# Mamba passes with joined B, C and dt products and a reordered tail, and recurrence steps with the last gate group last

**Profiler page.** How to read it: one execution, slowest core, us unless ns; L and a number is a source line. 1 busy time by engine, 2 the same in 40 slices (tenths; PEclk the granted TensorE clock), 3 DMA queues, 4 the chain that set the end, 5 groups by cost and what they waited for, 6 DMA issues and landing times.

```text
span 3039.8 us, 117378 instructions
## 1 busy us (share of the span) xinstructions
PE 2819.4 (93%) x48252; PEld 2473.7 (81%) x48252; DVE 1870.1 (62%) x10192; ACT 1145.8 (38%) x5347; POOL 370.6 (12%) x1215
## 2 busy tenths in 40 slices
PE   6889589999999999999999999999999999539999
PEld 4555489999999999999999999999999999514443
DVE  5776647484747566565748484757566565566763
ACT  2333216262525344343526162535344353323331
POOL 3000001010101111111101010101011111042200
PEclk8988685959586867778685959586867768669999
DMA  2000700000000000000000000000000000200000
GB/s 99 1 1 1 230 2 4 2 5 2 4 2 4 3 3 3 3 4 3 4 2 4 2 4 2 4 2 4 3 3 3 3 4 2 75 1 0 7 7 14
DMA packets 26068, 39.94 MB, mean 13 GB/s; under 512 B 8129, under 2 KB 18617, under 8 KB 25273
## 3 DMA queue, kind: packets, MB, share of 16 engines
q1 hardware_dynamic: 25529, 32.42, 3.2%
HBM read 30.32 MB, written 2.10 MB: 11 GB/s over the span
## 4 chain that ended last, share of the span: by engine, by line
PE 75%; DVE 17%; issue 4%; ACT 3%; POOL 1%; DMA 0%; DVEq 0%; SPq 0%; POOLq 0%; ACTq 0%
PE ps L683 24%; PE ps L742 22%; PE ps L754 10%; PE ps L840 4%; PE ps L857 3%; PE ps L808 3%; PE ps L653 2%; DVE smB L1251 2%; DVE XsA L1251 2%; DVE hfA L1292 1%; DVE hfB L1353 1%; ACT sB L977 1%; PE ps L636 1%; PE ps L527 1%; ACT tBc L979 1%
## 5 line engine op out<-in xcount | busy, mean ns | idle before, releaser
L683 PE MATMUL ps<-hfA,wA 128*128 128x4 bf16 (+2 forms) x18432 | 574.8, 169 | 62.2 <-DVE hfA L1292 37.3
L683 PE MATMUL ps<-hfB,wB 128*128 128x4 bf16 (+2 forms) x18432 | 581.9, 169 | 38.1 <-DVE hfB L1353 34.1
L683 PEld LDWEIGHTS ps<-hfA,wA 128*128 128x128 bf16 x18432 | 532.8, 104 | 103.4 <-DVE hfA L1292 34.3
L683 PEld LDWEIGHTS ps<-hfB,wB 128*128 128x128 bf16 x18432 | 537.8, 104 | 60.7 <-DVE hfB L1353 28.6
L1413 DVE TENSOR_TENSOR sgM<-sgM,ps 128x256 f32<-128x256 f32 x352 | 148.3, 421 | 592.8 <-ACT sgM L985 592.8
L742 PE MATMUL ps<-hA,arena 128*128 128x128 f32 x3392 | 471.7, 290 | 0.0
L742 PEld LDWEIGHTS ps<-hA,arena 128*128 128x128 f32 x3392 | 441.8, 206 | 0.0
L985 ACT ACTIVATE sgM<-ps 128x256 f32<-128x256 f32 x352 | 135.2, 384 | 797.5 <-PE ps L742 797.5
L754 PE MATMUL ps<-hE,arena 128*128 128x128 f32 x2816 | 372.0, 275 | 0.0
L754 PEld LDWEIGHTS ps<-hE,arena 128*128 128x128 f32 x2816 | 342.8, 192 | 0.0
L742 PE MATMUL ps<-hW,arena 128*128 128x128 f32 x2240 | 299.8, 275 | 0.0
(11 more groups left out here) (254 smaller groups left out, 3588.6 us busy)
## 6 DMA issues: line engine op xcount, KB each, us to landing
arena<-in_rg SPq DMA_DIRECT2D x7, 640.0 KB, 7.4
arena<-in_ru SPq DMA_DIRECT2D x7, 640.0 KB, 7.9
arena<-in_rd SPq DMA_DIRECT2D x7, 640.0 KB, 8.0
arena<-in_xT SPq DMA_DIRECT2D x2, 1024.0 KB, 8.0
outT<-arena SPq DMA_DIRECT2D x8, 256.0 KB, 2.5
arena<-in_fWinT SPq DMA_DIRECT2D x1, 2040.0 KB
arena<-in_WinT SPq DMA_DIRECT2D x1, 1160.0 KB, 9.7
arena<-in_fWoutT SPq DMA_DIRECT2D x1, 1024.0 KB
```

What stands on the lines that cost most here:

```text
L683: last = mm_(y[:, m - lo, q, 0:parts], w3[:, part, k, cols[m] * P:(cols[m] + 1) * P], h3[:, 0:parts, k], start=part == 2 and m == lo and k ...
```

**Starting point.**

| what | before |
|---|---|
| median of three executions | 3034.11 us (3032.83 to 3043.35) |
| profiled execution | 3041.54 us, its span 3039.8 us |
| TensorE busy | 2819.4 us (93%) |
| VectorE busy | 1870.1 us (62%) |
| ScalarE busy | 1145.8 us (38%) |
| granted TensorE clock, mean | 0.774 |
| granted clock from 100 to 170 us (Mamba) | 0.95 |
| granted clock from 890 to 930 us (steps of A and B) | 0.57 |
| chain that ended last | PE 75%, DVE 17%, issue 4%, ACT 3% |

**Task.**

```python
# Mamba, for each of the 4 sequences (Di=512, Ns=64, 8 heads)
proj = x @ W_in.T                      # [z | x_conv | B | C | dt]
xc   = silu(causal_conv4(x_conv))
dt   = clip(softplus(dt_raw + dt_bias), 1e-4, 0.5)
cum  = cumsum(-exp(A_log) * dt)        # within a chunk
y    = (C B^T * exp(cum_i - cum_j) * mask) @ (xc * dt) + C @ state * exp(cum)
state = exp(total) * state + B^T @ (exp(total - cum) * dt * xc)
y    = y / rms(y) * silu(z)
out  = y @ W_out.T

# A, 512 steps in order
f = sigmoid([x_t, h] @ w_W + w_b); r, o = split(f)
h = o * h + (1 - o) * tanh(x_t @ wx_W + wx_b + r * (h @ wh_W + wh_b))

# B, 512 steps in order: LSTM with 256 states
i, c~, o gates from x_t @ Wk + h @ Wr;  c = (1-i') * c~ + i' * c;  h = o * tanh(c)
```

**Change tried.** Weights of B and C change places, so that B, C and dt lie in the order C, B, dt. For each chunk the transposed product gives B and dt together (72 columns, 2 products instead of 4), and one pair of products gives C and B for the whole sequence in one bank of 128 partitions instead of two pairs in two banks of 64. VectorE takes dt after the first of the four convolution taps and runs softplus between the taps; the second pair of x sigmoids and silus goes behind it. The decays of chunk 0 stand ahead of the last z gate, the last z product behind the B C products. A square root on one element goes ahead of the last y. The output product signals each half, the addition of each half waits only for its own, and the next x products wait for each half. In the recurrence steps all three parts of all groups but the last are computed first, then the three parts of the last group.

```diff
--- before.py
+++ after.py
@@ -30,7 +30,7 @@
 UN = T // P
 XM = ((2, 3), (0, 1))
 ROWB, YBANK = (2, 3, 0), (5, 1)
-OFF_X, OFF_B, OFF_C, OFF_DT = DI, 2 * DI, 2 * DI + NS, 2 * DI + 2 * NS
+OFF_X, OFF_C, OFF_B, OFF_DT = DI, 2 * DI, 2 * DI + NS, 2 * DI + 2 * NS
 DPROJ = OFF_DT + NH
 FAR = -3.0e38
 TINY = 1.2e-38
@@ -500,7 +500,7 @@
         def _(pe):
             mm_ = nc.tensor.matmul
             prime(pe, [(p_bdt, 1), (p_bc, 1), (p_xc, KI), (p_st, 1), (p_z, KI), (p_cum, 1), (p_cb, UN), (p_xt, UN),
-                       (p_y, UN), (p_yt, UN), (p_out, 1)])
+                       (p_y, UN), (p_yt, UN), (p_out, KD)])
 
 
             pe.wait_ge(d_x, 16 * (5 + KD))
@@ -519,31 +519,28 @@
             pe.wait_ge(c_set, 15)
             bdt = ps[:, 7, 0:UN * 72].rearrange("p (c n) -> p c n", c=UN)
 
-            def x_proj(g, u_ready):
+            def x_proj(g, u_ready, at):
 
                 pe.wait_ge(v_u, u_ready)
-                for m in XM[g]:
+                for i, m in enumerate(XM[g]):
+                    if g == 1:
+                        pe.wait_ge(v_x1, KD * (at - 1) + i + 1)
                     for k in range(KD):
                         last = mm_(ps[:, m], win[:, k, OFF_X + m * P:OFF_X + (m + 1) * P], uT[:, k],
                                    start=k == 0, stop=k == KD - 1)
                     last.then_inc(p_xc, 1)
 
-            x_proj(0, 2 * KD)
+            x_proj(0, 2 * KD, 1)
             for it in range(1, B + 1):
 
-                pe.wait_ge(v_x1, KD * it)
-                x_proj(1, KD * it + KD)
+                x_proj(1, KD * it + KD, it)
                 for c in range(UN):
                     for k in range(KD):
                         tk = uT[:, k, c * P:(c + 1) * P]
-                        mm_(bdt[:, c, 0:NS], tk, win[:, k, OFF_B:OFF_B + NS], start=k == 0, stop=k == KD - 1)
-                    for k in range(KD):
-                        tk = uT[:, k, c * P:(c + 1) * P]
-                        last = mm_(bdt[:, c, NS:], tk, win[:, k, OFF_DT:], start=k == 0, stop=k == KD - 1)
+                        last = mm_(bdt[:, c], tk, win[:, k, OFF_B:], start=k == 0, stop=k == KD - 1)
                 last.then_inc(p_bdt, 1)
-                for bank, off in ((4, OFF_B), (5, OFF_C)):
-                    for k in range(KD):
-                        last = mm_(ps[0:NS, bank], win[:, k, off:off + NS], uT[:, k], start=k == 0, stop=k == KD - 1)
+                for k in range(KD):
+                    last = mm_(ps[:, 4], win[:, k, OFF_C:OFF_C + 2 * NS], uT[:, k], start=k == 0, stop=k == KD - 1)
                 last.then_inc(p_bc, 1)
 
                 def z_proj(i):
@@ -587,12 +584,12 @@
                 mm_(ps[:, 7, 320:320 + UN * NH], one, lav, start=True, stop=True).then_inc(p_cum, 1)
                 z_proj(2)
                 rows(0)
-                z_proj(3)
                 pe.wait_ge(a_bc, 2 * it + 2)
                 for c in range(UN):
                     s_ = slice(c * P, (c + 1) * P)
                     last = mm_(ps[:, 6, s_], BT[:, s_], CT[:, s_], start=True, stop=True)
                 last.then_inc(p_st, 1)
+                z_proj(3)
                 turn_x(0)
                 rows(1)
                 turn_x(1)
@@ -600,6 +597,7 @@
                     if c == 0:
                         pe.wait_ge(a_st, it + 1)
                         pe.wait_ge(a_cum, 2 * it + 2)
+                        pe.wait_ge(a_ex, 2 * it + 2)
                     if c == 1:
                         pe.wait_ge(v_z, KI * it + KI)
                     if c >= 2:
@@ -621,7 +619,7 @@
                         rows(c + 2)
                         turn_x(c + 2)
                 pe.wait_ge(v_L, NH * UN * it + NH * UN)
-                x_proj(0, KD * it + 2 * KD)
+                x_proj(0, KD * it + 2 * KD, it + 1)
 
                 for c in range(UN):
                     pe.wait_ge(v_yn, UN * it + c + 1)
@@ -634,7 +632,7 @@
                 for m in range(KD):
                     for k in range(KI):
                         last = mm_(ps[:, m], wo0[:, k, m * P:(m + 1) * P], yg[:, k], start=k == 0, stop=k == KI - 1)
-                last.then_inc(p_out, 1)
+                    last.then_inc(p_out, 1)
 
 
             YA, YB = ([(lo, hi, ps[:, j, 0:(hi - lo) * QUAD * (SPL + 1) * B].rearrange("p (m q a b) -> p m q a b", q=QUAD,
@@ -685,15 +683,17 @@
                                            stop=part == 0 and k == KD - 1, skip_group_check=True)
                     return last
 
+                inner = Y[0:len(Y) - 1]
                 wait(pe, ready[0], n)
-                products(2, Y)
+                products(2, inner)
                 wait(pe, ready[1], n)
-                products(1, Y[0:1])
+                products(1, inner)
                 wait(pe, ready[2], n)
-                products(0, Y[0:1]).then_inc(done, 1)
-                for group in Y[1:]:
-                    products(1, [group])
+                for group in inner:
                     products(0, [group]).then_inc(done, 1)
+                for part in (2, 1):
+                    products(part, Y[-1:])
+                products(0, Y[-1:]).then_inc(done, 1)
 
             hAt = hA[:].rearrange("p k s b -> p k (s b)")
 
@@ -912,14 +912,13 @@
             x_sigmoids(1, 0)
             for it in range(1, B + 1):
 
-                def z_sigmoids(g):
-
-                    for i, m in enumerate(XM[g]):
-                        act.wait_ge(v_xc, KI * it + 2 * g + i + 1)
-                        act.wait_ge(p_z, KI * it + 2 * g + i + 1)
-                        fn(sgx[:, m], ps[:, m], ACT.Sigmoid).then_inc(a_sz, 1)
-
-                x_sigmoids(it, 1)
+                def z_sigmoid(i):
+
+                    m = XM[i // 2][i % 2]
+                    act.wait_ge(v_xc, KI * it + i + 1)
+                    act.wait_ge(p_z, KI * it + i + 1)
+                    fn(sgx[:, m], ps[:, m], ACT.Sigmoid).then_inc(a_sz, 1)
+
                 act.wait_ge(v_dt, 4 * it + 1)
                 nc.scalar.copy(Bt, bdt[:, :, 0:NS]).then_inc(a_bt, 1)
                 act.wait_ge(v_dt, 4 * it + 2)
@@ -927,25 +926,28 @@
                 act.wait_ge(a_e, it + 1)
                 fn(dt_l, dt_e, ACT.Ln, bias=1.0).then_inc(a_l, 1)
                 act.wait_ge(p_bc, it + 1)
-                nc.scalar.copy(BT, ps[0:NS, 4]).then_inc(a_bc, 1)
-                nc.scalar.mul(CT, ps[0:NS, 5], NS ** -0.5).then_inc(a_bc, 1)
-                z_sigmoids(0)
+                nc.scalar.copy(BT, ps[NS:, 4]).then_inc(a_bc, 1)
+                nc.scalar.mul(CT, ps[0:NS, 4], NS ** -0.5).then_inc(a_bc, 1)
+                x_sigmoids(it, 1)
+                z_sigmoid(0)
+                z_sigmoid(1)
                 act.wait_ge(p_cum, it + 1)
                 nc.scalar.copy(cum, cumP).then_inc(a_cum, 1)
-                z_sigmoids(1)
+                z_sigmoid(2)
                 act.wait_ge(p_st, it + 1)
                 nc.scalar.copy(STf, ps[:, 6]).then_inc(a_st, 1)
+                z_sigmoid(3)
+                act.wait_ge(v_dte, 2 * it + 1)
+                fn(dte, dte, ACT.Exp).then_inc(a_ex, 1)
+
+                def decay(c):
+
+                    act.wait_ge(v_L, NH * UN * it + NH * (c + 1))
+                    fn(Lb[:, c % 2], Lb[:, c % 2], ACT.Exp).then_inc(a_E, 1)
+
+                decay(0)
                 fn(ecd, totP, ACT.Exp).then_inc(a_cum, 1)
                 fn(ecum, cumP, ACT.Exp).then_inc(a_ex, 1)
-                act.wait_ge(v_dte, 2 * it + 1)
-                fn(dte, dte, ACT.Exp).then_inc(a_ex, 1)
-
-                def decay(c):
-
-                    act.wait_ge(v_L, NH * UN * it + NH * (c + 1))
-                    fn(Lb[:, c % 2], Lb[:, c % 2], ACT.Exp).then_inc(a_E, 1)
-
-                decay(0)
                 decay(1)
                 for c in range(UN):
                     act.wait_ge(v_y, UN * it + c + 1)
@@ -953,6 +955,8 @@
                     act.wait_ge(a_ss, UN * it + c + 1)
                     if c + 2 < UN:
                         decay(c + 2)
+                    if c + 3 == UN:
+                        fn(hq[:, 0, 0:1], one[:, 0:1], ACT.Sqrt)
                 act.wait_ge(v_ms, 2 * it + 1)
                 fn(ss[:, 2], ss[:, 1], ACT.Sqrt).then_inc(a_rs, 1)
                 x_sigmoids(it + 1, 0)
@@ -1117,9 +1121,9 @@
                 for k in range(KD):
                     ts(to[:, k], x_[:, k, b].rearrange("p b t -> p (b t)"), gate[:, k, b], None, ALU.mult).then_inc(v_u, 1)
 
-            def taps(at, g):
-
-                for j in range(TAPS):
+            def taps(at, g, js=range(TAPS)):
+
+                for j in js:
                     for i, m in enumerate(XM[g]):
                         w = conv[:, m, TAPS - 1 - j:TAPS - j]
                         if j == 0:
@@ -1139,18 +1143,19 @@
             taps(1, 0)
             silu_x(1, 0)
             for it in range(1, B + 1):
-                taps(it, 1)
+                taps(it, 1, range(1))
                 dve.wait_ge(p_bdt, it + 1)
```

(36 more changed lines are left out.)

**Predicted.** TensorE was taken to hold most of the Mamba chain of waits, and one ring through gate group 0 the 2.24 us step. Mamba 24 plus steps 16 made 40 us off 3034: 2994 us, range 2972 to 3016.

**After the run.** The kernel now needs 0.9% less time.

| what | before | after |
|---|---|---|
| median | 3035.57 us (4 executions) | 3013.8 us (3013.39 to 3014.42, 4 executions) |
| ratio after to before | | 0.991, 95% interval 0.9894 to 0.9926 |
| profiled execution | 3041.54 us, span 3039.8 us | 3013.72 us, span 3012.0 us |
| TensorE, VectorE, ScalarE busy | 2819.4, 1870.1, 1145.8 us | 2812.0, 1855.4, 1111.3 us |
| granted TensorE clock, mean | 0.774 | 0.774 |

The kernel became 0.9% faster, by 21.8 us in the medians. In the profiled executions 27.8 us went, 25.5 us of them ahead of the first product of the recurrences. The last two lines are distances of the copies of A's state that GpSimd makes once a step, from the timeline of each trace. Some 1.3 us of the 25.5 are no effect of the change: the first input had landed at 12.81 us before and at 11.52 us after.

A forecast was written before the change was run, and what follows sets the result against it.

The forecast's parts named there:

- Mamba 24 us: Four Mamba passes: 7.9 us a pass on paper, taken as 6 us for stalled taps and later x silus; 24 us.
- the 16 us of the steps: Recurrence steps: 14 us from 480 paired steps plus some 2 us from 64 single steps.
- 14 us from the paired steps: 480 paired steps: A's first group done after 24 products, not 28; only 0.03 us free on VectorE; 14 us.
- a stall of 0.1 us a step: Paired steps: part 1 products wait for state's remainder sooner; 48 us lost against Mamba's 24, about 3058 us; slower by >0.5%: 0.03.
- The unpaired steps: The 64 single recurrence steps: the new product order adds some 2 us of gain.
- The joined products: Each Mamba pass: separate dt products go, 1.7 us; B and C become one pair instead of two, 2.5 us.
- The last z product: Each Mamba pass: this 1.73 us product leaves the path to the first decays.
- The output add: Between Mamba passes: 1.97 us for both halves, covered by the other half's products and the next x product.

**Why the time fell in the range and half of the terms did not come out.**

**What made the kernel faster.** The Mamba part, and only it. With the Mamba part alone the kernel took 3013.2 us against 3013.8 us with the whole change; with the new order of the steps alone it took 3038.03 us against 3038.06 us before. The forecast gave Mamba 24 us. Measured by that part alone it is 24.9 us (3038.06 less 3013.2). In the traces the way from the first x product to the row products became 2.4, 2.5, 4.1 and 5.9 us shorter in the four passes, and the output add left the path, 2.0 us between passes and 0.8 us behind the last. The forecast total, 2994 us, was 20 us too low; the 16 us of the steps are most of that.

**The term that failed: 14 us from the paired steps.** The reasoning was: A's first gate group is complete after 24 products instead of 28, VectorE can sum it 0.03 us after it could before, so the period falls by 0.03 us. The first half came true. In the medians over the paired steps A's first sum follows B's state after 0.08 us instead of 0.11 us, and A's state after 1.12 us instead of 1.15 us. The period did not follow: 31 periods took 70.51 us before and 70.45 us after. The step that failed was to treat one link of the ring as free while the rest stood still.

The new order also asks for the third part of A's state after 16 products instead of 20. In most steps that part was not there yet: TensorE paused ahead of the 17th product, by 0.06 us in the median and 0.12 us at times, and A's 36 weight loads took 1.10 us instead of 1.04 us. The delay travels on. A's second sum waits for the end of these products; the third part of B's state stands behind that sum on VectorE; B's 17th product waits for that part; and B's first sum followed B's state after 0.985 us. It was 0.977 us in the kernel before, and 0.963 us in a kernel where VectorE computes the third part of A's state sooner and the pause is gone. B's products themselves start 0.22 us after B's state in all three. The next link of B on VectorE stands behind A's state and also waits for B's first sum and its sigmoid. It started 1.45 us after B's state instead of 1.46 us: what the way over A had won, 0.03 us, was left unused because the way over B became the longer one. This is read from the traces: after the change the operation starts 0.03 us after that sigmoid's end.

The prediction had named a stall of 0.1 us a step as the way to a slower kernel, but another one: the products of part 1 waiting for the state's remainder after 8 products. That one is not there; in the median A's ninth load starts 0.46 us after A's state in both kernels.

**What holds the paired step at 2.2 us.** A ring that goes from B's state to B's state by two ways of nearly the same length. One is 20 products, B's first sum and its sigmoid; the other, behind B's state on VectorE, is A's first sum, its sigmoid, A's tanh and A's state. They meet at one operation for B on VectorE, and from there it is B's last sum, its sigmoid, B's tanh and B's state, 0.79 us. With 12 of the 72 products left out both ways ended together, 1.43 us after B's state; a period took 2.22 us and the whole kernel 3003.6 us. Had TensorE been the bound, 0.35 us a step would have gone, 168 us. With the third part of A's state computed 0.1 us sooner, the operation where the ways meet also came at 1.43 us, but B's last sum stood behind the third part, and the kernel took 3024.6 us. So TensorE, busy for 65.07 us of 66 in this stretch, costs a step some 0.02 us and no more. The new order leaves B's first group at 20 products: it shortens one of the two ways alone.

**The unpaired steps.** They were put at 2 us. In the 32 steps of A alone, 31 periods fell from 70.14 to 67.40 us, 2.7 us. With the new order alone they took 67.48 us. Nothing else stands in VectorE's queue there, and the earlier sum pays.

**The joined products: size right in one pass of three, path different.** The forecast was 1.7 us a pass for dt and 2.5 us for B and C, 4.2 in all, and 7.9 us with the others, cut to 6 because the softplus and x silus were moved. From the first x product to the row products the third pass went from 18.2 to 14.0 us, 4.1 by the unrounded times. In the second pass it went from 16.5 to 14.0, in the fourth from 19.9 to 14.0 us. What varied was the kernel before: its B and C products took 3.58, 4.98 and 6.56 us in the three passes, at a mean granted clock of 1.00, 0.72 and 0.54, and I had read one of them. After the change all three stretches take 14.0 us, since ScalarE holds them: behind the dt products stand loads of tables for exponential, logarithm and sigmoid, 1.28 us each, and the row products wait for a z silu that waits for them. TensorE stood idle for 1.44 us before those row products. No run takes the joined products or the earlier softplus back alone, so what each of them gave is read from the traces.

The Trainium skill, page "ScalarE: Activation LUTs", section "What ACT_TABLE_LOAD costs", gives some 1283 ns for a load and about 1380 ns of drain with it. The trace agrees with the first, 1.28 us. It doesn't show the second: the load starts at 172.14 us, 0.02 us after the copy before it ends, and the exponential starts at 173.43 us.

**The last z product: 1.7 us forecast, 0.3 us found.** It was to leave the path to the first decays. It did leave the path to their subtraction on VectorE, but their exponential on ScalarE stands behind the last z sigmoid and a table load, and the first y products wait for it. From the row products to the y products it was 10.0 us before and after. With the z product put back alone the stretch took 10.3 us and the kernel 3017.1 us, 3.3 us more, with intervals that overlap.

**The output add: 2.0 us forecast a pass, 2.0 us found.** After the change the next x product starts as the output product ends. With the add in one stretch again it stood between the passes for 1.97 us, and the kernel took 3019.4 us, 5.6 us more, though the intervals of the two ratios overlap. In the last pass only half of it came: the output products end at 293.17 us, the add of the second half starts at 293.27 and takes 1.04 us, and the first input product of the recurrences, which waits for both halves, starts at 294.46.

**The early square root: no term in the forecast.** In the kernel before, a table load of 1.28 us ahead of the square root stood on the chain of waits in the first and in the fourth pass. After the change it stands there in neither. No run takes this step back alone, so its worth is not measured.

So the Mamba total was right in part by luck. From first x product to first x product the first pass gained 5.2 us, the second 2.7 us and the third 7.3 us; from there to the first input product of the recurrences the fourth gained 8.9 us. The forecast was 6 us for each. What was gained also depends on the execution that is read: from the first x product to the first input product of the recurrences the kernel before took 298.2 us, and the kernel with only the new order of the steps, whose Mamba part is the same, 295.0 us. After the change it was 274.0 us. In the second pass the stretch from the first y products to the end of the output products even grew, from 38.5 to 40.3 us, and why stays open.

**What to carry to other kernels.**

Before an earlier signal is priced, list what else the new order asks for sooner; here the gain of a sum 0.03 us earlier and a pause of 0.06 us came from the same move and cancelled. Where one engine alternates between two recurrences, follow each ring through all engines back to its own start, price only what lies on the longest, and no further than to the length of the next. The chain of waits may rest on an engine with back-to-back work that isn't the bound: leaving out a few of its instructions shows at once what the next ring is worth.

**What the runs showed that I had not expected.**

The share of TensorE in the chain of waits rose from 75% to 81% while its busy time fell from 2819.4 to 2812.0 us. The new order of the steps doesn't explain it: with the Mamba part alone, so with the steps as before, the share was 82%, and with the new order of the steps alone it was 82% too. The period of a paired step was 2.24 or 2.25 us in the median in all of them. So the share moved by 6 or 7 points with nothing to show for it in the steps, and why stays open.

The Trainium skill, page "Perfetto Trace Analysis", section "Identifying the Most-Contended Engine", advises to judge how much is left on TensorE by the busy share of its weight loads, beside its share of the peak rate, and to optimise the most contended engine first. In the paired steps after the change that share is 62.25 of 66 us, 94%, and yet a sixth of the products gone shortened a block only from 70.45 to 69.97 us. Here the measurement decides against going by that share.

In one execution an idle gap ahead of large products went with more than its own time. With the add in one stretch, the x products behind it ran in the third pass of the profiled execution at a mean granted clock of 0.68, so for a part at the lower level of 1.2 GHz, and took 5.38 us; in the changed kernel, without the gap, they ran at 1.00, the level of 2.4 GHz, and took 3.43 us. Both lines are windows over these products, first of the kernel with the add in one stretch, then of the changed kernel (stretch: its length, busy us of PE, PEld, DVE, ACT and POOL, granted clock, DMA):

```profile
171.40:176.80 5.40, 5.40 (x11) 2.44 (x11) 0.75 (x1) 0.00 (x0) 0.00 (x0) 0.68 0.00 0
```

```profile
166.30:169.80 3.50, 3.50 (x12) 1.58 (x10) 1.95 (x4) 0.00 (x0) 0.00 (x0) 1.00 0.00 0
```

That execution took 3026.97 us, 7.6 us more than the median of its kernel, so this is not what the kernel mostly does. The kernel before, with the same gap, took 3.70 us for them in its third pass, at 1.00, so the gap alone doesn't settle the clock; what does stays open.
